# Placing the odd groups' kernels from GpSimd's queue, and moving additions, tables and evictions around it

## The chip, the cores and the metric

One NeuronCore of one Trainium2 chip runs the whole program. The metric is device time in microseconds of one execution; the median of three runs is used. Each engine (TensorE = PE, VectorE = DVE, ScalarE = ACT, GpSimd = POOL, SyncE = SP) works through its own queue in order; semaphores order the engines among each other.

## What is computed

```python
x = x + L0_ffn(L0_cond(x, cond_512, ...), ...)
x = x + L1_ffn(L1_cond(x, cond_512, ...), ...)
```

`x` has 64 samples of 32 channels by 512. `cond` is four convolution layers (same, upsample, same, downsample) whose kernels are scaled per sample by a style vector and normalised. `L0_ffn` sends each of 2048 rows to 4 of 16 experts (gated, 512 to 256 to 512) and adds a shared expert; `L1_ffn` is a base product of 512 by 512, to which a sum of 2 of 8 low-rank experts is added:

```python
out = einsum(zw, Wd) + (silu(x @ Sg.T) * (x @ Su.T)) @ Sd.T        # L0, zw = silu(g)*u*weight
result = einsum('bnd,od->bno', x, W_base) + b_base + delta         # L1
```

## The kernel before

The 64 samples make 16 groups (`NG`) of four samples, 128 rows each, worked in 8 pairs (`NB`). The four layers are folded into one composite convolution per sample, so each group has its own composite kernel. For a group g, `back2`, `back1`, `back0` (TensorE) and `a3`, `a2`, `a1`, `a0` (ScalarE the high half, VectorE the low half of each fp32 number) make a compact kernel; `place_kernel(eng, c, g)` (L388 ff., its DMAs are line L401) spreads it with eight DMAs of 80 KB into the `composite` tile; `apply(pe, c, g)` then waits for `s_placed` and runs the convolution, 30 products. There are two buffers of each, for even and odd g.

First stage (c = 0). TensorE's loop i over the pairs does, in this order: `back2` of the next pair, `apply` of group 2i, `back1`, turning the rows of the pair before, `back0`, `apply` of group 2i+1, the gate's products of pair i-1, `back0`, and the ranks of pair i-2 (`ranks`, L1153 to L1156), from which VectorE (`place_rows`) makes the rows' slots in the experts' lists (`slot`, L1570). GpSimd's `scatters(i - 2)` waits for these slots and then issues eight indirect DMAs (L2044), four for each group, which send the rows to their experts. Even groups' kernels are placed from SyncE's queue, which also loads `x` (`load_x`) and saves rows (`keep_crow`); odd groups' ones, from group 3 on, from ScalarE's queue:

```python
for i in range(NB):                       # ScalarE, L943 ff.
    ...
    if 0 < i < NB:
        place_kernel(act, 0, 2 * i + 1)
```

GpSimd also splits the experts' weight packages into high and low halves (`split_piece`, L1991 and L1994), loads them (`load_pack`, L1985 and L1987), and in the first loops does package 0 in four pieces.

Then come 16 tiles of the shared expert (`shared_tiles`), with the routing plan in VectorE's gaps, and 79 tiles of the experts (`tiles`), a loop over pairs of tiles on each engine. `plan_results` and `plan_results_rows` (L1713 to L1726) make `yslot`, the rows at which each token later finds its four results; they stand behind the first two pairs.

Second stage (c = 1). The compact kernels of all groups are made while GpSimd gathers the four results of each token (`gather(g)`, L2102) and VectorE adds them up (`combine(g)`, L1827). `x1` so made is saved, loaded back as the convolution's input (`load_x1`) and as the residual (`residual(g)`), to which GpSimd adds the base bias (`add_bias(g)`, L2085); `result(u)` (L1895) adds the residual to the products. Even groups' kernels are placed from SyncE, odd ones from GpSimd, in queue order with the gathers and bias additions. The exact sums at the rows' ends (`ends_sums` on TensorE, `ends_evict` on VectorE, four steps 0 to 3) are made for four groups at a time; `edges_p` (L877) is what the last step leaves.

Of the kernel before, what the change touches and what calls it, by code (L numbers as in the profile page):

```python
# [56 lines left out]
def build(nc, a, out):  # L57
# [6 lines left out]
    with ctx:  # L64
# [343 lines left out]
        def _(sp):  # L408
# [37 lines left out]

            load_x(1)
            load_x(2)
            for u in range(2):
                place_kernel(sp, 0, u)  # L450
            sp.wait_ge(s_fw[1], 1)
# [78 lines left out]
            for g in range(EARLY_SUMS):  # L530
                summed(g)
                if g < 2:
                    load_x1(g)
                if g == 0:
                    place_kernel(sp, 1, 0)
                if g == 6:
                    load_x1(2)
                    load_x1(3)
            for i in range(NB + 2):
                if i + 1 < NB:  # L540
                    place_kernel(sp, 1, 2 * i + 2)
                for u in range(2):
                    if 0 <= 2 * i - 2 + u < NG:
                        residual(2 * i - 2 + u)
                for u in range(2):
                    if 0 <= 2 * i - 4 + u < NG:
                        store_out(2 * i - 4 + u)
                if 2 * i + 4 < NG:
                    load_x1(2 * i + 4)
                for g in SUMS.get(i, ()):  # L550
                    summed(g)
                if 2 * i + 5 < NG:
                    load_x1(2 * i + 5)
# [351 lines left out]
        def _(act):  # L905
# [35 lines left out]
            for i in range(NB):  # L941
                n = i + 1
                if n < NB:  # L943
                    a2_high(act, n)
                if n + 1 < NB:
                    a3_high(act, n + 1)
                if 0 < i < NB:
                    place_kernel(act, 0, 2 * i + 1)
                if n < NB:
                    x_high(act, 0, 2 * i + 2)  # L950
                    a1_high(act, n)
                conv_rows(act, 0, 2 * i)
                if i > 0:
                    for u in range(2):
                        xt_high_of(act, 0, 2 * i - 2 + u)
                if n < NB:
                    a0_high(act, 0, 2 * n)
                    x_high(act, 0, 2 * i + 3)
                conv_rows(act, 0, 2 * i + 1)
                if i > 0:  # L960
                    gate_tanh(i - 1)
                if n < NB:
                    a0_high(act, 0, 2 * n + 1)
            for u in range(2):
                xt_high_of(act, 0, NG - 2 + u)
            gate_tanh(NB - 1)
            out_scales(act, 1)

# [108 lines left out]

            act.activation(warm[:, 1:2], ident[:, 0:1], ACT.Exp)
            for k in range(-2, NB):
                n = NB + k  # L1080
                if k + 2 < NB:
                    a2_high(act, n + 2)
                if k + 3 < NB:
                    a3_high(act, n + 3)
                if 0 <= k + 1 < NB:
                    a1_high(act, n + 1)
                if k >= 0:
                    for u in range(2):
                        a0_high(act, 1, 2 * k + u)
                if k in (4, 5):  # L1090
                    x_high(act, 1, k - 4)
# [20 lines left out]
        def _(pe):  # L1112
# [62 lines left out]
            demods(1)  # L1175
            bias_sums(pe, 1, 0)
            for i in range(NB):
# [5 lines left out]
                if i == 0:  # L1183
                    bias_sums(pe, 1, 1)
                apply(pe, 0, 2 * i)
                if i == 0:
                    bias_sums(pe, 1, 2)
                if i == 1:
# [12 lines left out]
                if n < NB:  # L1201
                    back0(pe, 2 * n)
                apply(pe, 0, 2 * i + 1)
                if i > 0:
                    gate(i - 1)
# [232 lines left out]
        def _(dve):  # L1438
# [161 lines left out]
            scales(1)  # L1600
            bias_evict(dve, link, 1, 0)
            dve.wait_ge(s_gate_in, 96)
# [4 lines left out]
            for i in range(NB):  # L1607
                n = i + 1
                logits, choose, _ = routing[i - 1]
                if n < NB:  # L1610
                    a2_low(dve, n)
                if i == 0:
                    bias_evict(dve, link, 1, 1)
                if n + 1 < NB:
                    a3_low(dve, n + 1)
                if n < NB:
                    x_low(dve, 0, 2 * i + 2)
                    if i == 0:
                        bias_evict(dve, link, 1, 2)
                    a1_low(dve, n)  # L1620
                if i > 0:
# [7 lines left out]
                if n < NB:  # L1629
                    a0_low(dve, 0, 2 * n + 1)  # L1630
                if i > 1:
                    routing[i - 2][2](3, (224, 480))
# [143 lines left out]

            def tiles(h0, n, between=()):
                def pair(h):
                    xt_low(h + 1, 0)
                    zt_low(h, 0)  # L1780
                    gated(h, 1)
                    xt_low(h + 1, 1)
                    zt_low(h, 1)
                    gated(h + 1, 0)
# [3 lines left out]
                gated(h0, 0)  # L1788
                for k, part in enumerate(between):
                    pair(h0 + k)  # L1790
                    part()
                with dve.Fori(len(between), n - 1) as i:
                    pair(h0 + i)
                h = h0 + n - 1
                xt_low(h + 1, 0)
# [124 lines left out]
            for i in range(NB + 2):  # L1920
# [18 lines left out]
                if 0 < i <= NB:  # L1939
                    weigh()  # L1940
                for n, g in enumerate(SUMS.get(i, ())):
                    combine(g)
                    if n == 0 and i in ENDS:
                        ends_evict(dve, link, ENDS[i], 3)
                if i in ENDS and i not in SUMS:
                    ends_evict(dve, link, ENDS[i], 3)
                if 0 < i <= NB:
# [7 lines left out]
        def _(pool):  # L1955
# [56 lines left out]
            load_pack(0)  # L2012
            load_pack(1)
            pool.wait_ge(s_edges, 1)
            pool.wait_ge(s_bias_step, 8)
# [6 lines left out]
            def early_piece(k):  # L2022
# [5 lines left out]
                if n == PIECES - 1:  # L2028
                    pool.wait_ge(s_pk, 2 * m + 2)
                    load_pack((2, 5, 3)[m])  # L2030

# [16 lines left out]

            for i in range(NB - 1):
                for u in range(2):  # L2050
                    if 2 * i + u < EARLY_PACKS * PIECES:
                        pool.wait_ge(s_xl[0], 2 * i + 3 + u)
                        early_piece(2 * i + u)
                if i > 1:
                    scatters(i - 2)
            for i in (NB - 3, NB - 2):
                scatters(i)
            pool.wait_ge(s_conv[0], NG)
            load_pack(4)
            scatters(NB - 1)  # L2060
# [45 lines left out]
            for g in range(EARLY_SUMS + 2):  # L2106
                gather(g)
                if g == 3:
                    place_kernel(pool, 1, 1)
            for i in range(NB + 1):  # L2110
                if 2 * i + 3 < NG:
                    place_kernel(pool, 1, 2 * i + 3)
                for g in SUMS.get(i, ()):
                    if g + 2 < NG:
                        gather(g + 2)
                if i > 0:
                    for u in range(2):
                        add_bias(2 * i - 2 + u)

# [75 lines left out]
```

## Time and profile before

| | us |
|---|---|
| median of 3 runs | 999.08 |
| lowest, highest | 996.26, 1002.24 |
| the profiled execution | 1002.32 |
| its span, first to last instruction | 1000.5 |
| first stage, about | 0 to 228 |
| shared tiles, about | 228 to 324 |
| expert tiles, about | 324 to 736 |
| second stage, about | 736 to 1000 |

The mean granted clock of TensorE is 0.932 of full speed. How to read the rows further down: a timeline gives start, duration and what an engine did, with the idle time just before it and what ended that. PE is a product, PEld its weight load, ACTq and SPq are DMA issues of these queues. The chain of waits is followed back from the last instruction; what stands in it had nothing beside it that was later.

### The profile page before, as it was taken

The numbers are of one execution on the slowest core, as the hardware profiler recorded it, in microseconds if no ns is written. First come the engines' busy times: TensorE is split into PE (matmuls) and PEld (weight loads), VectorE is DVE, ScalarE is ACT, GpSimd is POOL, SyncE is SP. The second block draws the span as 40 slices with busy tenths as digits, with TensorE's granted clock in tenths as the row PEclk, the third lists the DMA queues.
The fourth block names the chain that finished last, engine by engine and source line by source line (L and its number), as shares of the span: only waits on it lengthen the run. The fifth ranks groups of instructions, "written<-read, shape, count | busy, mean of one in ns | idle before, by whom it ended". The sixth has DMA issues, their size and how long they took to land.

```text
span 1000.5 us, 17408 instructions
## 1 busy us (share of the span) xinstructions
PE 885.8 (89%) x4998; PEld 761.6 (76%) x4999; DVE 462.9 (46%) x1348; ACT 351.3 (35%) x923; POOL 476.3 (48%) x456
## 2 busy tenths in 40 slices
PE   4878698978998989999969999999969769788997
PEld 4878688977776767777757777777758768787996
DVE  6824344443574542323212323323249876665655
ACT  2424335333222323333323343433334332222331
POOL 4424054446488861529699990000028674532541
PEclk9779799877999989999989999999999989888999
DMA  7296688977998656547667733343449799865651
GB/s 170 65 260 163 187 275 256 287 231 245 310 327 233 189 147 168 154 119 201 200 184 200 207 105 105 105 106 105 144 129 253 261 276 272 241 183 140 166 157 63
DMA packets 117441, 189.86 MB, mean 190 GB/s; under 512 B 19728, under 2 KB 59664, under 8 KB 117008
## 3 DMA queue, kind: packets, MB, share of 16 engines
q1 hardware_dynamic: 67264, 79.76, 30.3%
q0 software_dynamic: 24288, 75.81, 25.9%
q10 hardware_dynamic: 25840, 33.70, 9.7%
q8 instruction: 24, 0.39, 0.2%
q14 instruction: 25, 0.20, 0.1%
HBM read 108.66 MB, written 59.57 MB: 168 GB/s over the span
## 4 chain that ended last, share of the span: by engine, by line
PE 57%; DVE 7%; POOL 6%; DMA 4%; issue 2%; ACT 1%; ACTq 1%; SPq 1%; POOLq 0%; DVEq 0%
PE bank L715 45%; PE bank L1231 4%; POOL gath L2102 2%; PE bank L725 2%; PE bank L1249 2%; DMA x_tile<-in_x 2%; DMA gath<-tile_y,yslot 2%; POOL pack L1994 1%; POOL composite L401 1%; PE bank L833 1%; PE bank L733 1%; DVE csum L1827 1%; DMA composite<-kernels1a 1%; POOL pack L1991 1%; DVE A L664 1%
## 5 line engine op out<-in xcount | busy, mean ns | idle before, releaser
L715 PE MATMUL bank<-pack,xT 128*128 (+1 forms) x1332 | 364.8, 414 | 19.6 <-POOL pack L1994 8.6
L715 PEld LDWEIGHTS bank<-pack,xT 128*128 128x128 f32 x1332 | 242.0, 193 | 65.7 <-issue 11.5
L715 PE MATMUL bank<-pack,zT 128*128 (+1 forms) x570 | 151.0, 400 | 13.1 <-DVE zT L1736 13.1
L715 PE MATMUL bank<-xin,composite 128*128 128x256 f32 x960 | 136.4, 305 | 21.6 <-DMA composite<-kernels 14.7
L1731 DVE TENSOR_TENSOR xT<-bank,xT 128x512 fp32r<-128x512 f32 x95 | 65.5, 691 | 193.1 <-ACT xT L973 193.0
L715 PEld LDWEIGHTS bank<-xin,composite 128*128 128x128 f32 x960 | 132.3, 217 | 24.6 <-DMA composite<-kernels 16.9
L715 PEld LDWEIGHTS bank<-pack,zT 128*128 128x128 f32 x570 | 104.7, 189 | 44.8 <-issue 16.2
L725 PE MATMUL bank<-A,back_taps 128*128 128x224 f32 (+2 forms) x720 | 111.4, 312 | 23.2 <-DVE A L664 21.2
L725 PEld LDWEIGHTS bank<-A,back_taps 128*128 128x128 f32 x720 | 103.5, 204 | 26.8 <-DVE A L664 23.5
L2044 POOL DMA_INDIRECT sorted_x<-prow,slot x64 | 62.4, 976 | 74.7 <-DVE slot L1570 45.6
L1994 POOL TENSOR_TENSOR pack<-rawp,pack 128x1552 fp32r<-128x1552 f32 (+1 forms) x28 | 92.2, 3292 | 3.2
L2102 POOL DMA_INDIRECT gath<-tile_y,yslot x64 | 68.7, 1073 | 33.7 <-DVE csum L1827 14.7
L1741 DVE TENSOR_TENSOR z<-bank,sg 128x256 f32<-128x256 f32 x95 | 40.3, 424 | 86.2 <-ACT sg L983 86.2
L988 ACT ACTIVATE ty<-bank 128x512 f32<-128x512 f32 x79 | 47.2, 597 | 92.3 <-PE bank L715 92.3
L973 ACT ACTIVATE xT<-bank 128x512 fp32r<-128x512 f32 x95 | 56.4, 596 | 64.8 <-ACT ty L988 35.1
L1991 POOL CAST pack<-rawp 128x1552 fp32r<-128x1552 f32 (+1 forms) x28 | 39.0, 1391 | 72.4 <-PE bank L715 34.9
L983 ACT ACTIVATE sg<-bank 128x256 f32<-128x256 f32 x95 | 36.5, 384 | 102.9 <-PE bank L715 100.5
L2089 POOL MEMSET ends_x<- 128x64 f32 x4 | 0.4, 156 | 135.3 <-PE bank L715 135.3
L636 ACT ACTIVATE crow<-bank,out_scale 128x254 f32<-128x254 f32 x64 | 32.4, 558 | 86.5 <-PE bank L715 78.8
L978 ACT ACTIVATE zT<-bank 128x256 fp32r<-128x256 f32 x95 | 36.5, 384 | 69.8 <-PE bank L1249 65.7
L1231 PE MATMUL bank<-con,tin 128*128 128x128 f32 x380 | 60.0, 282 | 0.0
L1231 PEld LDWEIGHTS bank<-con,tin 128*128 128x128 f32 x380 | 45.2, 143 | 18.8 <-issue 11.5
(297 smaller groups left out, 1138.7 us busy)
## 6 DMA issues: line engine op xcount, KB each, us to landing
tin<-sorted_x SPq DMA_DIRECT2D x79, 256.0 KB, 3.1
tile_y<-ty ACTq DMA_DIRECT2D x79, 256.0 KB, 3.6
rawp<-in_packs POOLq DMA_DIRECT2D x53, 256.0 KB, 5.3
rawp<-in_packs POOLq DMA_DIRECT2D x12, 528.0 KB, 7.4
composite<-kernels SPq DMA_DIRECT2D x72, 80.0 KB
raw<-in_packs POOLq DMA_DIRECT2D x20, 256.0 KB, 6.0
composite<-kernels ACTq DMA_DIRECT2D x56, 80.0 KB
xrow<-in_x SPq DMA_DIRECT2D x16, 256.0 KB, 4.1
```

Of the source, the lines that this page charges most:

```text
L715: mm = pe.matmul(dst, lhs(p), rhs(q), start=start and k == 0, stop=stop and k == n - 1)
L725: mm = pe.matmul(dst, lhs(p), rhs(q), start=k == 0, stop=k == n - 1, skip_group_check=True)
L973: act.activation(xT[:, u, 0, :, :].rearrange("p c t -> p (c t)"), bank[6 + u][:, :], ACT.Copy)\
L978: act.activation(zT[:, u, 0, :, :].rearrange("p c t -> p (c t)"), bank[2 + u][:, 0:I0], ACT.Copy)\
L988: act.activation(ty[:, u, :], bank[4 + u][:, :], ACT.Copy).then_inc(s_ty, 1)
L1231: mm = pe.transpose(bank[6 + u][:, j * P:(j + 1) * P], tin[:, u, j * P:(j + 1) * P], ident)
L1731: tt(xT[:, u, 1, :, :].rearrange("p c t -> p (c t)"), bank[6 + u][:, :], xT[:, u, 0, :, :].rearrange("p c t -> p (c t)").bitcast(F), SUB). ...
L1741: tt(z[:, u, :], bank[u][:, I0:GU], sg[:, u, :], MUL).then_inc(s_tz, 1)
L1991: pool.tensor_copy(pack[:, place(m), 0, cols], raws[RAW[m]][:, cols]).then_inc(s_pk_hi, 1)
L1994: ins = pool.tensor_tensor(pack[:, place(m), 1, cols], raws[RAW[m]][:, cols], pack[:, place(m), 0, cols].bitcast(F), SUB)
L2044: pool.indirect_dma_start(out=xs, out_offset=bass.IndirectOffsetOnAxis(ap=slot[:, g, k:k + 1], axis=0), in_=prow[:, u, :], in_offset=None) ...
L2102: pool.indirect_dma_start(out=gath[:, u, k, :], out_offset=None, in_=ys, in_offset=bass.IndirectOffsetOnAxis(ap=yslot[:, g, k:k + 1], axis ...
```

## The change

First stage: the placements of odd groups leave ScalarE's queue for GpSimd's, ahead of the loop's package pieces and scatters; group 1's goes from SyncE to GpSimd too. SyncE places group 0 ahead of the load of group 2. The load of package 2 moves behind the stage. `out_scales(act, 1)` moves from the stage's end into loop 2; the second stage's bias sums and their evictions move some places later in loop 0.

Expert tiles: the two parts of the result plan move from the first two pairs of tiles to the last two in the loop, into the middle of a pair.

Second stage: residuals and bias additions of groups 0 and 1 come early, bias additions stand ahead of placements and gathers, group 3's placement ahead of gather 10, group 2's one position earlier in SyncE's queue; the last eviction of the ends stands ahead of the combinations; the load of the exponential's table comes later.

```diff
@@ sync
             load_x(1)
+            place_kernel(sp, 0, 0)
             load_x(2)
-            for u in range(2):
-                place_kernel(sp, 0, u)
...
                 if g == 6:
                     load_x1(2)
                     load_x1(3)
+                    for u in range(2):
+                        residual(u)
+                if g == EARLY_SUMS - 2:
+                    place_kernel(sp, 1, 2)
             for i in range(NB + 2):
-                if i + 1 < NB:
+                if 0 < i < NB - 1:
                     place_kernel(sp, 1, 2 * i + 2)
                 for u in range(2):
-                    if 0 <= 2 * i - 2 + u < NG:
+                    if 1 < i <= NB:
                         residual(2 * i - 2 + u)
@@ scalar
-                if 0 < i < NB:
-                    place_kernel(act, 0, 2 * i + 1)
...
+                if i == 2:
+                    act.wait_ge(s_bias_step, 8)
+                    out_scales(act, 1)
...
             gate_tanh(NB - 1)
-            out_scales(act, 1)
...
-            act.activation(warm[:, 1:2], ident[:, 0:1], ACT.Exp)
             for k in range(-2, NB):
...
+                if k == 0:
+                    act.activation(warm[:, 1:2], ident[:, 0:1], ACT.Exp)
@@ tensor
             demods(1)
-            bias_sums(pe, 1, 0)
             for i in range(NB):
...
                 if i == 0:
-                    bias_sums(pe, 1, 1)
+                    bias_sums(pe, 1, 0)
                 apply(pe, 0, 2 * i)
                 if i == 0:
-                    bias_sums(pe, 1, 2)
+                    bias_sums(pe, 1, 1)
...
                 apply(pe, 0, 2 * i + 1)
+                if i == 0:
+                    bias_sums(pe, 1, 2)
@@ vector
-            def tiles(h0, n, between=()):
-                def pair(h):
+            def tiles(h0, n, amid):
+                def pair(h, part=None):
                     xt_low(h + 1, 0)
                     zt_low(h, 0)
                     gated(h, 1)
+                    if part:
+                        part()
                     xt_low(h + 1, 1)
                     zt_low(h, 1)
                     gated(h + 1, 0)
...
-                for k, part in enumerate(between):
-                    pair(h0 + k)
-                    part()
-                with dve.Fori(len(between), n - 1) as i:
+                with dve.Fori(0, n - 1 - len(amid)) as i:
                     pair(h0 + i)
+                for k, part in enumerate(amid):
+                    pair(h0 + n - 1 - len(amid) + k, part)
...
-                for n, g in enumerate(SUMS.get(i, ())):
+                if i in ENDS:
+                    ends_evict(dve, link, ENDS[i], 3)
+                for g in SUMS.get(i, ()):
                     combine(g)
-                    if n == 0 and i in ENDS:
-                        ends_evict(dve, link, ENDS[i], 3)
-                if i in ENDS and i not in SUMS:
-                    ends_evict(dve, link, ENDS[i], 3)
@@ gpsimd
             load_pack(0)
             load_pack(1)
+            place_kernel(pool, 0, 1)
...
                     pool.wait_ge(s_pk, 2 * m + 2)
-                    load_pack((2, 5, 3)[m])
...
             for i in range(NB - 1):
+                if i > 0:
+                    place_kernel(pool, 0, 2 * i + 1)
                 for u in range(2):
                     if 2 * i + u < EARLY_PACKS * PIECES:
                         pool.wait_ge(s_xl[0], 2 * i + 3 + u)
                         early_piece(2 * i + u)
                 if i > 1:
                     scatters(i - 2)
+            place_kernel(pool, 0, NG - 1)
             for i in (NB - 3, NB - 2):
                 scatters(i)
             pool.wait_ge(s_conv[0], NG)
+            load_pack(2)
             load_pack(4)
...
                 gather(g)
                 if g == 3:
                     place_kernel(pool, 1, 1)
+                if g == EARLY_SUMS:
+                    for u in range(2):
+                        add_bias(u)
+                    place_kernel(pool, 1, 3)
             for i in range(NB + 1):
-                if 2 * i + 3 < NG:
+                if i > 1:
+                    for u in range(2):
+                        add_bias(2 * i - 2 + u)
+                if i > 0 and 2 * i + 3 < NG:
                     place_kernel(pool, 1, 2 * i + 3)
                 for g in SUMS.get(i, ()):
                     if g + 2 < NG:
                         gather(g + 2)
-                if i > 0:
-                    for u in range(2):
-                        add_bias(2 * i - 2 + u)
```

On GpSimd, first stage, from the last piece of package 0 on, this stood before (`prow` is a group's rows read back, `sorted_x` the experts' lists):

```order
L1994 TENSOR_TENSOR pack_49<-rawp_54,pack_49 128x776 [waits pack_high]
L1985 DMA rawp_54<-in_packs 64x2x512 [waits pack_ready]
L1985 DMA rawp_54<-in_packs 64x2x512 x3
L1987 DMA rawp_54<-in_packs 128x1056
L2038 DMA prow_97<-token_x 128x512 [waits crow_saved0]
L2038 DMA prow_97<-token_x 128x512 [waits crow_saved1]
L2044 DMA sorted_x<-prow_97,slot_109 34816x512 [waits slots_ready,scatter_rows_in0]
L2044 DMA sorted_x<-prow_97,slot_109 34816x512 x3
L2044 DMA sorted_x<-prow_97,slot_109 34816x512 [waits scatter_rows_in1]
L2044 DMA sorted_x<-prow_97,slot_109 34816x512 x3
L2038 DMA prow_97<-token_x 128x512 [waits scattered0,crow_saved0]
```

And now, at the same place:

```order
L1999 TENSOR_TENSOR pack_49<-rawp_54,pack_49 128x776 [waits pack_high]
L401 DMA composite_55<-kernels0_140 32x5x128 [waits a0_ready,pack_ready,conv_bank0]
L401 DMA composite_55<-kernels0_140 32x5x128 x7
L2043 DMA prow_97<-token_x 128x512 [waits crow_saved0]
L2043 DMA prow_97<-token_x 128x512 [waits crow_saved1]
L2049 DMA sorted_x<-prow_97,slot_109 34816x512 [waits slots_ready,scatter_rows_in0]
L2049 DMA sorted_x<-prow_97,slot_109 34816x512 x3
L2049 DMA sorted_x<-prow_97,slot_109 34816x512 [waits scatter_rows_in1]
L2049 DMA sorted_x<-prow_97,slot_109 34816x512 x3
L401 DMA composite_55<-kernels0_140 32x5x128 [waits conv_bank0,a0_ready]
L401 DMA composite_55<-kernels0_140 32x5x128 x7
L2043 DMA prow_97<-token_x 128x512 [waits scattered0,crow_saved0]
```

The package's load is gone from here, and eight placement DMAs stand ahead of each pair's scatters and behind the pair before's; the pattern repeats up to group 15.

On GpSimd, second stage, from the gathers of groups 4 and later on, this stood before (four DMAs a gather):

```order
L2102 DMA gath_155<-tile_y,yslot_90 128x512 x28
L401 DMA composite_55<-kernels1a_141 32x5x128 x8
L2102 DMA gath_155<-tile_y,yslot_90 128x512 x8
L401 DMA composite_55<-kernels1a_141 32x5x128 x8
L2102 DMA gath_155<-tile_y,yslot_90 128x512 x8
L2085 TENSOR_TENSOR res_158<-res_158,bb_114 128x512 x2
L401 DMA composite_55<-kernels1a_141 32x5x128 x8
```

And now:

```order
L2111 DMA gath_155<-tile_y,yslot_90 128x512 x24
L2094 TENSOR_TENSOR res_158<-res_158,bb_114 128x512 x2
L401 DMA composite_55<-kernels1a_141 32x5x128 x8
L2111 DMA gath_155<-tile_y,yslot_90 128x512 x12
L401 DMA composite_55<-kernels1a_141 32x5x128 x8
L2111 DMA gath_155<-tile_y,yslot_90 128x512 x8
L2094 TENSOR_TENSOR res_158<-res_158,bb_114 128x512 x2
L401 DMA composite_55<-kernels1a_141 32x5x128 x8
```

Gather 10 now follows the first two additions and group 3's placement, and the additions of groups 2 and 3 stand ahead of group 7's placement.

## Rows read from the trace of the kernel before

**Rows 1.** The page, its first part: busy us (share of the span), instructions of each engine.
```profile
PE 885.8 (89%) x4998; PEld 761.6 (76%) x4999; DVE 462.9 (46%) x1348; ACT 351.3 (35%) x923; POOL 476.3 (48%) x456
```
**Rows 2.** Windows, the first stage's main stretch: start:end, length, then each engine's busy us.
```profile
113.00:216.00 103.00, 93.96 (x691) 91.47 (x690) 44.87 (x180) 43.54 (x135) 43.96 (x49) 0.90 0.81 244
```
**Rows 3.** Timeline of TensorE, first stage: start, us, line, operation, [idle before <- what ended it].
```profile
112.69 5.34 PE L715 MATMUL bank<-xin,composite 128*128 128x256 f32 x30 [7.72 <-DMA composite<-kernels]
...
121.47 0.38 PE L1156 MATMUL bank<-before,con 128*128 128x16 f32 x2
...
132.48 3.88 PE L715 MATMUL bank<-xin,composite 128*128 128x256 f32 x30
...
212.22 3.88 PE L715 MATMUL bank<-xin,composite 128*128 128x256 f32 x30 [1.08 <-DMA composite<-kernels]
```
**Rows 4.** Timeline of ScalarE, the pair of groups 8 and 9.
```profile
151.01 0.66 ACT L613 ACTIVATE xin<-xrow 128x512 fp32r<-128x512 f32 x1 [6.11 <-issue]
```
**Rows 5.** The chain of waits: start, us, what (three stretches of it).
```profile
208.40 3.77 DMA composite<-kernels
...
229.76 0.21 ACT out_scale L622
...
231.95 0.11 ACT out_scale L623
...
248.40 9.98 DMA x_tile<-in_x
...
820.30 5.91 DMA composite<-kernels1a
```
**Rows 6.** Timeline of GpSimd, first stage, and its placement of group 3 in the second.
```profile
95.52 2.37 POOL L1985 DMA_DIRECT2D rawp<-in_packs  x4 [0.30 <-POOL pack L1994]
...
124.32 1.05 POOL L2044 DMA_INDIRECT sorted_x<-prow,slot  x1 [24.79 <-DVE slot L1570]
...
133.39 0.96 POOL L2044 DMA_INDIRECT sorted_x<-prow,slot  x1 [0.30 <-issue]
...
221.57 1.00 POOL L2044 DMA_INDIRECT sorted_x<-prow,slot  x1 [0.93 <-DVE slot L1570]
...
817.42 4.64 POOL L401 DMA_DIRECT2D composite<-kernels1a  x8
```
**Rows 7.** Timeline of TensorE, the second and fourth expert tiles' last products.
```profile
342.35 1.65 PE L715 MATMUL bank<-pack,zT 128*128 x6 [1.49 <-DVE zT L1736]
...
356.73 2.92 PE L715 MATMUL bank<-pack,zT 128*128 x6 [4.22 <-DVE zT L1736]
```
**Rows 8.** Timeline of VectorE, first and late expert tiles, second stage.
```profile
336.59 3.02 DVE L1713 TENSOR_SCALAR plan<-plan 128x16 f32<-128x16 f32 x1
...
348.23 2.21 DVE L1721 TENSOR_TENSOR hot_all<-hot_all,plan 128x1024 f32<-128x1024 f32 x1
350.48 3.38 DVE L1723 CAST slots_f<-slot 128x64 f32<-128x64 int32 x1
...
705.12 0.69 DVE L1731 TENSOR_TENSOR xT<-bank,xT 128x512 fp32r<-128x512 f32 x1 [2.71 <-ACT xT L973]
...
822.66 3.11 DVE L1827 SCALAR_TENSOR_TENSOR csum<-gath,wnow,csum 128x512 f32<-128x512 f32 x4 [2.56 <-DMA gath<-tile_y,yslot]
```
**Rows 9.** Timeline of TensorE, second stage.
```profile
807.83 8.94 PE L715 MATMUL bank<-xin,composite 128*128 128x256 f32 x60
...
826.25 5.27 PE L715 MATMUL bank<-xin,composite 128*128 128x256 f32 x30 [6.84 <-DMA composite<-kernels1a]
...
861.32 5.49 PE L715 MATMUL bank<-pack,xT 128*128 128x512 f32 x12 [5.09 <-DVE yo L1895]
...
884.73 2.79 PE L833 MATMUL bank<-ends_y,fw_again 128*128 128x48 f32 x12 [2.77 <-DVE ends_y L847]
...
905.48 1.97 PE L783 MATMUL bank<-con,crow 128*128 128x128 f32 x8 [4.44 <-DVE edges_p L877]
```
**Rows 10.** The page, costliest groups: xcount | busy us, mean ns | idle before, releaser.
```profile
L2102 POOL DMA_INDIRECT gath<-tile_y,yslot x64 | 68.7, 1073 | 33.7 <-DVE csum L1827 14.7
```

More of the change, by code:

```diff
@@ L1600, in _ @@
             scales(1)
-            bias_evict(dve, link, 1, 0)
             dve.wait_ge(s_gate_in, 96)
@@ L1611, in _ @@
                     a2_low(dve, n)
+                if n + 1 < NB:
+                    a3_low(dve, n + 1)
+                if i == 0:
+                    bias_evict(dve, link, 1, 0)
+                if n < NB:
+                    x_low(dve, 0, 2 * i + 2)
+                    a1_low(dve, n)
                 if i == 0:
                     bias_evict(dve, link, 1, 1)
[L1614 to L1620, printed above, removed]
                 if i > 0:
@@ L1630, in _ @@
                     a0_low(dve, 0, 2 * n + 1)
+                if i == 0:
+                    bias_evict(dve, link, 1, 2)
                 if i > 1:
```

## The prediction

> **What bounds the kernel now.** Read the busy shares first: TensorE is busy 89% of the span [rows 1], so time is won or lost where it waits, stretch by stretch. In the first stage's main stretch it is busy 93.96 of 103 us [rows 2]. The timeline of TensorE there [rows 3] shows the largest wait that is left: 7.72 us before group 5's convolution for its placed kernel. Each pair of groups takes some 20 us: from group 5's convolution at 112.69 to group 15's at 212.22 five pairs pass in 99.5 us. ScalarE's timeline shows a pause in each pair [rows 4]: it sits 6.11 us in the issue of eight placement DMAs. The chain of waits [rows 5] gives the landing of a placement after its last issue, 3.77 us, and GpSimd's timeline [rows 6] the eight scatters of a pair: first at 124.32, last ending at 134.35, 10.0 us of issue, after 24.79 us of waiting for the slots.
>
> **Part 1, the placements on GpSimd: the cycle.** GpSimd runs its queue in order. In loop i it now places group 2i+1 and then scatters pair i-2. That scatter needs slots which exist only after TensorE's ranks at the end of loop i, and those stand behind group 2i+1's convolution. The next placement, of 2i+3, stands behind the ten microseconds of scatters, and loop i+1 needs it in its middle. So a ring closes that was not there before, when ScalarE placed while GpSimd scattered. Once round:
> - convolution to the first scatter: 112.69 to 124.32 [rows 3, 6] = 11.63 us. It holds 5.34 us for thirty products right after a wait; in the last pair they took 3.88, and the way there was 212.22 to 221.57 = 9.35 with one product group fewer. Since TensorE will now wait in each loop, I take 11.6; the low end is 9.35.
> - the eight scatters: 10.0 us [rows 6].
> - the placement: eight issues on GpSimd took 4.64 us in the second stage [rows 6], with 0.3 us ahead.
> - landing: no row shows GpSimd's placements waited for. ScalarE's took 3.77 us, SyncE's 5.91 beside gathers [rows 5]; I take the middle, 4.85. Ends 3.77 and 6.9, the latter with a microsecond for the scatters' data ahead of it in its own queue.
>
> That is 31.4 us instead of 19.9. Before this I must see whether an earlier cover hides it: TensorE's own way from the end of the ranks, 121.85, to the next odd convolution, 132.48, is 10.6 us [rows 3]; the ring's share (2.5 us to the first scatter, 10.0, 4.9, 4.85) is 22 us, so over ten stay open. The ring is passed for groups 7, 9, 11, 13 and 15: 5 x 31.4 - 99.5 = **+57.5 us**. Ends: 5 x 28.0 - 99.5 = +40 and 5 x 33.5 - 99.5 = +68.
>
> The landing is the place to weigh a rule. The row nearest to it is 3.77 us [rows 5]. The Trainium skill, "DMA: Bandwidth & Descriptors", section "Anatomy of one DMA", fits a GpSimd DMA with 2.0 us plus bytes over 436 GB/s, which for 80 KB is an estimate of 2.2 us; by it the ring is 28.8 us and the whole sum below falls by 13 us. No row here shows a landing that short.
>
> **Part 2, up to group 5.** The load of package 2, issued at 95.52 [rows 6], shared the DMA engines with ScalarE's placement of group 5, and TensorE waited 7.72 us; the load now comes after the stage. Group 5's placement follows the fourth piece of package 0, so it starts where that load started, 95.5; plus 4.64 plus 4.85 it lands at 105.0, against 112.69: -7.7. The placement of group 0 ahead of a load, and the later bias sums, may start the first convolution up to 4 us sooner, but group 1's placement now queues behind two packages; I add -1.3. **-9 us**, ends -12 and 0.
>
> **Part 3, the hand-over.** `out_scales(act, 1)` leaves the chain, where it lasted from 229.76 to 232.06 [rows 5]: **-2.5 us** (ends -3.3 and 0). In loop 2, where it goes, it stands beside the ring's wait. Package 2 is now loaded together with package 4 during the shared tiles. There the chain waited 9.98 us for a residual tile [rows 5] while one package was in flight; a second one behind it in the same queue lengthens this by a part only: **+3 us**, ends 0 and +10. Package 2 itself is split long after.
>
> **Part 4, the routing tables.** `plan_results` and its rows move from the first two pairs of expert tiles to the last two. They cost TensorE waits of 1.49 and 4.22 us, and 2.92 us for six products which took 1.65 after the short wait [rows 7], 7 us in all. One small operation in each part took 3.02 and 3.38 us on VectorE [rows 8], while GpSimd was splitting packages; GpSimd has none to split at the end. At the new place VectorE has 2.71 us free after the gate [rows 8]; an estimate from the same rows is that the first part, 4.4 us with the 3.02, fits without them, and the second, which began at 348.23 and was over before TensorE went on at 356.73, is left with about 4 us and overruns by 1. **-6 us**, ends -8 and 0. GpSimd's clearing of the composite tile waits for this now, but ends before the last tile.
>
> **Part 5, the second stage.** The stalls aimed at [rows 9]: 5.09 us for the output row, whose bias stood behind gathers 13 and 14 and is now added much earlier (with the slow products after it, twelve in 5.49 us against twice 1.65, -7); 2.77 us at 884.73, the same for groups 2 and 3 (-5 with what follows); 4.44 us for the edges, now evicted ahead of a combination (-7 with what follows); 6.84 us for group 2's placement, whose issue ended at 820.30 [rows 5] and which may now start when group 0's convolution ends, half of the way from 807.83 to 816.77 (-3). A new one stands against them: group 3's placement, with two additions, comes ahead of gather 10, and it waits for group 1's convolution, which ended at 816.77 [rows 9]. Gather 10 ended where that placement began, 817.42, and the placement took 4.64 us [rows 6]; now the gather starts behind it, at 822.4, and with four issues of 1.07 + 0.3 us [rows 10] ends at 827.9, ten later. VectorE's combination of it began at 822.66 after a wait [rows 8], and behind it stand the lower halves that TensorE asks for at 831.5, when group 2's convolution ends [rows 9]: those slip to about 838.5, +7, and +2 for slow products. Later loops pay some 0.7 us each for additions ahead of placements, +2. **-11 us**, ends -22 and +5.
>
> **Sum.** +57.5 - 9 - 2.5 + 3 - 6 - 11 = +32 us on the profiled execution's 1002.32 us: 1034. That execution lies 3.2 us over the median of the three runs, 999.08; taken off, **1031 us**. A measurement of this kernel can tell some 0.5% from no change, 994 to 1004.
>
> **Rivals.**
> - *The ring does not bind* (other side). If GpSimd reaches each placement before TensorE asks for it, the first stage only loses ScalarE's 6.11 us pauses and the late package: the pairs' 19.9 us shrink towards TensorE's busy share of them, 19.9 x 93.96 / 103 = 18.2 [rows 2]; at 18.5, five times -1.4 = -7, and -9 - 7 - 2.5 + 3 - 6 - 11 = -32.5: **967 us**. It decides at 10 us: the way from ranks through scatters and placement to its landing would have to be no longer. For it: GpSimd is idle half of the span [rows 1]. Against it: the scatters alone are 10.0 us, and the queue's order has no way round. Chance 0.08. The Trainium skill, "DMA: Bandwidth & Descriptors", section "Issuing engines are not separate DMA queues", says that spreading DMAs over issuing engines saves only the sequencer's time; read alone, that leads here, to a gain of ScalarE's issue time.
> - *The ring at its short end*, 28 us: the sum falls by 17, **1014 us**. For it: the quickest rows. Against: they belong to an engine that did not wait. Chance 0.10.
> - *The second stage pays and the packages collide*: +5 instead of -11, +10 instead of +3: **1054 us**. For it: gather 10's delay is as sure as the gains are. Against: four separate stalls are taken away. Chance 0.14.
> - That the placements do not move is ruled out by the order of GpSimd's instructions.
>
> **How the numbers follow.** The forecast, the ring at about 31 us, gets 0.68; its terms' ends, taken together as independent, give about 18 us to either side. Low 1008 takes in most of the short ring, high 1052 reaches towards the last rival; left out are the rival at 967, a part of that at 1054 and the tails, together 2 in 10. Faster by over 0.5%: 0.08 (the first rival); within: 0.05 (low tails of forecast and short ring); slower: 0.87.
>
> **What would show it.** Right: five waits of TensorE of about 10 us each before odd convolutions 7 to 15, ended by placements; scatters directly followed by eight placement DMAs on GpSimd; groups 7 to 15 some 31 us apart; no 7.72 us wait at group 5; no plan operations of 3 us after the first expert tiles; a wait of 7 to 10 us near the second stage's group 2, and none for the output row after it. Wrong: odd convolutions still 20 us apart, or placements landing under 3 us after their last issue, or a first stage that ends less than 25 us later.

## The result, and the profile after

The changed kernel takes **1042.3 us** (median of 4; 1032.8 to 1049.3) against 998.5 us of the kernel before on the same chip: ratio **1.040, 95% interval 1.032 to 1.048**. 1031 was predicted. The profiled execution is the longest of the four and counts as slow, 1049.3 us (the others took 1032.8 to 1043.9), so a few us of what is compared below belong to it alone. Its span is 1047.3 us (before: 1000.5), at a mean granted clock of 0.901 (before 0.932).

The page, busy shares and the group of the convolutions (the kernel before had 21.6 us of waits in this group):

```profile
PE 897.9 (86%) x4998; PEld 774.0 (74%) x4999; DVE 462.3 (44%) x1348; ACT 351.6 (34%) x923; POOL 513.4 (49%) x520
...
L718 PE MATMUL bank<-xin,composite 128*128 128x256 f32 x960 | 140.2, 312 | 68.2 <-DMA composite<-kernels 66.8
```

TensorE does the same 4998 instructions, and the waits for a placed kernel grew by some 50 us. The timeline of TensorE shows where, to be set beside [rows 3]; the last row is the first long turn of taps in the second stage, that is, of the products with `back_taps` with which its compact kernels are made:

```profile
71.69 5.71 PE L718 MATMUL bank<-xin,composite 128*128 128x256 f32 x30 [10.66 <-DMA composite<-kernels]
...
94.17 6.31 PE L718 MATMUL bank<-xin,composite 128*128 128x256 f32 x30 [5.59 <-DMA composite<-kernels]
...
113.31 3.79 PE L718 MATMUL bank<-xin,composite 128*128 128x256 f32 x30
...
140.87 5.29 PE L718 MATMUL bank<-xin,composite 128*128 128x256 f32 x30 [6.81 <-DMA composite<-kernels]
151.49 3.77 PE L718 MATMUL bank<-xin,composite 128*128 128x256 f32 x30
169.99 5.99 PE L718 MATMUL bank<-xin,composite 128*128 128x256 f32 x30 [9.95 <-DMA composite<-kernels]
...
199.67 6.44 PE L718 MATMUL bank<-xin,composite 128*128 128x256 f32 x30 [9.80 <-DMA composite<-kernels]
...
230.09 6.58 PE L718 MATMUL bank<-xin,composite 128*128 128x256 f32 x30 [10.12 <-DMA composite<-kernels]
...
258.94 5.90 PE L718 MATMUL bank<-xin,composite 128*128 128x256 f32 x30 [13.87 <-DMA composite<-kernels]
...
786.55 6.71 PE L728 MATMUL bank<-A,back_taps 128*128 128x384 f32 x27 [3.51 <-DVE A L667]
```

Odd groups wait before each convolution from 7 to 15, even ones (151.49) do not. Group 5, which waited 7.72 us before, waits no more, yet starts no sooner: groups 1 and 3 now wait 10.66 and 5.59 us ahead of it. GpSimd's timeline, to be set beside [rows 6], has one turn of the ring:

```profile
54.05 4.62 POOL L401 DMA_DIRECT2D composite<-kernels  x8
...
182.20 1.01 POOL L2049 DMA_INDIRECT sorted_x<-prow,slot  x1 [13.80 <-DVE slot L1575]
...
191.51 0.96 POOL L2049 DMA_INDIRECT sorted_x<-prow,slot  x1 [0.30 <-issue]
192.47 4.64 POOL L401 DMA_DIRECT2D composite<-kernels  x8
```

It waits 13.80 us for the slots, scatters, and places in the same moment as the last scatter ends; 199.67 follows from it. In four stretches (from the rows above, [rows 3] and the same turn of taps, which began at 741.11 before):

| stretch | before | after | difference | predicted |
|---|---|---|---|---|
| start to group 5's convolution | 112.7 | 113.3 | +0.6 | -9 |
| group 5's to group 15's (ring) | 99.5 | 145.6 | +46.1 | +57.5 |
| to the second stage's turn of taps | 528.9 | 527.6 | -1.3 | -5.5 |
| from there to the end | 259.4 | 260.8 | +1.4 | -11 |
| sum | 1000.5 | 1047.3 | +46.8 | +32 |

In the second stage (TensorE first, then GpSimd and VectorE; beside [rows 6, 8, 9]):

```profile
866.15 3.89 PE L718 MATMUL bank<-xin,composite 128*128 128x256 f32 x30 [1.36 <-DMA composite<-kernels1a]
...
882.75 1.52 PE L836 MATMUL bank<-ends_x,fw_again 128*128 128x48 f32 x6 [12.70 <-DVE xT L707]
```
```profile
862.81 4.64 POOL L401 DMA_DIRECT2D composite<-kernels1a  x8 [0.80 <-PE bank L718]
867.76 1.03 POOL L2111 DMA_INDIRECT gath<-tile_y,yslot  x1 [0.30 <-issue]
```
```profile
877.39 3.11 DVE L1834 SCALAR_TENSOR_TENSOR csum<-gath,wnow,csum 128x512 f32<-128x512 f32 x4 [11.26 <-DMA gath<-tile_y,yslot]
```

Group 2's wait fell from 6.84 to 1.36 us. Then TensorE waits 12.70 us for lower halves (`xT`), which stand behind a combination that waits for gather 10, and that stands behind the first two additions and group 3's placement. The additions wait too, for their residual rows, but end just as group 1's convolution frees the placement:

```profile
859.49 2.53 POOL L2094 TENSOR_TENSOR res<-res,bb 128x512 f32<-128x512 f32 x2 [5.50 <-DMA res<-x_rows]
```

### The profile page after: what moved, and what is told of

It is laid out like the page before. It is cut to its first block, busy times and chain, and to the rows that moved or that the text cites. A ratio compares the mean times of both kernels' runs of the same rounds, so it can differ in the third digit from the quotient of the medians.

```text
span 1047.3 us, 17409 instructions
## 1 busy us (share of the span) xinstructions
PE 897.9 (86%) x4998; PEld 774.0 (74%) x4999; DVE 462.3 (44%) x1348; ACT 351.6 (34%) x923; POOL 513.4 (49%) x520
## 4 chain that ended last, share of the span: by engine, by line
PE 66%; POOL 11%; DVE 10%; DMA 7%; issue 4%; ACT 1%; ACTq 0%; SPq 0%; POOLq 0%; DVEq 0%
PE bank L718 50%; PE bank L1236 4%; PE bank L728 3%; POOL composite L401 3%; POOL sorted_x L2049 3%; DMA composite<-kernels 3%; DVE csum L1834 2%; PE bank L836 2%; DMA x_tile<-in_x 2%; PE bank L736 2%; PE bank L1254 2%; POOL pack L1999 2%; PE bank L737 1%; DMA gath<-tile_y,yslot 1%; POOL gath L2111 1%
## 5 line engine op out<-in xcount | busy, mean ns | idle before, releaser
L718 PE MATMUL bank<-xin,composite 128*128 128x256 f32 x960 | 140.2, 312 | 68.2 <-DMA composite<-kernels 66.8
L718 PEld LDWEIGHTS bank<-xin,composite 128*128 128x128 f32 x960 | 136.4, 223 | 70.1 <-DMA composite<-kernels 68.1
L2049 POOL DMA_INDIRECT sorted_x<-prow,slot x64 | 64.8, 1012 | 113.9 <-DVE slot L1575 79.7
L2087 POOL MEMSET composite<- 128x5120 f32 x1 | 4.4, 4382 | 124.2 <-DVE yslot L1732 124.2
```

What stands on the lines that cost most here:

```text
L718: mm = pe.matmul(dst, lhs(p), rhs(q), start=start and k == 0, stop=stop and k == n - 1)
L2049: pool.indirect_dma_start(out=xs, out_offset=bass.IndirectOffsetOnAxis(ap=slot[:, g, k:k + 1], axis=0), in_=prow[:, u, :], in_offset=None) ...
```

## The experiments

The table has, for each kernel, its four stretches from the profiled execution (bounded as above), its median and the ratio to the kernel before.

| kernel | to gr. 5 | 5 to 15 | to taps | to end | median us | ratio (95%) |
|---|---|---|---|---|---|---|
| before | 112.7 | 99.5 | 528.9 | 259.4 | 998.5 to 1002.5 | 1 |
| after | 113.3 | 145.6 | 527.6 | 260.8 | 1042.3 | 1.040 (1.032, 1.048) |
| e1_order | 112.7 | 102.0 | 523.6 | 255.0 | 993.7 | 0.989 (0.981, 0.997) |
| e2_act | 103.8 | 100.7 | 527.7 | 255.2 | 978.6 | 0.974 (0.967, 0.981) |
| e3_pool_only | 116.7 | 151.1 | 527.3 | 258.4 | 1054.1 | 1.048 (1.039, 1.056) |
| e4_stage2_only | 111.9 | 100.7 | 526.6 | 258.6 | 996.6 | 0.993 (0.990, 0.997) |
| e5_group1_first | 104.0 | 144.2 | 525.9 | 256.1 | 1032.0 | 1.026 (1.017, 1.034) |
| e7_plan_only | 110.9 | 101.1 | 521.1 | 265.9 | 992.4 | 0.989 (0.982, 0.995) |
| e11_all_act | 102.0 | 99.7 | 518.1 | 244.6 | 969.0 | 0.968 (0.963, 0.973) |
| e12_all_pool | 101.3 | 101.5 | 523.0 | 241.3 | 971.5 | 0.971 (0.966, 0.977) |
| e13_act_pack2_early | 110.0 | 101.0 | 520.4 | 245.1 | 971.3 | 0.968 (0.963, 0.973) |
| e14_pack2_late | 104.0 | 99.2 | 533.3 | 258.4 | 997.7 | 0.997 (0.993, 1.001) |
| e15_rows_ahead | 103.5 | 99.7 | 521.2 | 241.2 | 967.1 | 0.969 (0.966, 0.973) |
| e16_stage2_gather10 | 110.8 | 102.4 | 531.9 | 238.7 | 985.4 | 0.989 (0.982, 0.997) |

A stretch that an edit does not touch differs by some us between executions: "to taps" is 526.6 to 531.9 in before, e3, e4 and e16.

**The ring: order alone (e1_order).** The changed kernel, scatters behind the next placement:

```diff
-                if i > 1:
-                    scatters(i - 2)
+                if i > 2:
+                    scatters(i - 3)
             place_kernel(pool, 0, NG - 1)
-            for i in (NB - 3, NB - 2):
+            for i in (NB - 4, NB - 3, NB - 2):
```

> The changed kernel with the scatters of each pair one turn later on GpSimd, so that they stand behind the next placement and not ahead of it; the same instructions, another order. Theory of the ring: the odd convolutions of groups 7 to 15 are again 19 to 21 us apart, TensorE's waits of some 10 us ahead of them are gone, and the time falls from 1042 by about 5 x 10 = 50 to 985 to 1000 us. Rival: placements are slow on GpSimd because their data share its queue with the scatters' data, whatever the order: the odd convolutions stay 26 us or more apart and the time stays over 1020 us.

Measured: 993.7 us; the five pairs take 102.0 us instead of 145.6. No odd convolution from 7 to 15 waits any more; even ones wait up to 4.07 us (TensorE's timeline, of this kernel), and GpSimd's timeline says how full its queue is:

```profile
188.30 5.18 PE L718 MATMUL bank<-xin,composite 128*128 128x256 f32 x30 [4.07 <-DMA composite<-kernels]
```
```profile
120.97 4.53 POOL L401 DMA_DIRECT2D composite<-kernels  x8 [11.53 <-DVE kernels L667]
125.49 1.10 POOL L2043 DMA_DIRECT2D prow<-token_x  x2
130.84 1.05 POOL L2049 DMA_INDIRECT sorted_x<-prow,slot  x1 [4.25 <-DMA prow<-token_x]
...
141.62 4.63 POOL L401 DMA_DIRECT2D composite<-kernels  x8 [0.83 <-issue]
```

From placement to placement 20.65 us pass, 4.25 of them waiting for the token rows: GpSimd's turn is as long as TensorE's. The same instructions in another order give back 44 of the 46 us, so the ring is shown, and the rival of slow placements on GpSimd has fallen.

**The ring alone on the kernel before (e3_pool_only).**

```diff
-                if 0 < i < NB:
-                    place_kernel(act, 0, 2 * i + 1)      # ScalarE
...
+                if i > 0:
+                    place_kernel(pool, 0, 2 * i + 1)     # GpSimd, ahead of scatters(i - 2)
...
+            place_kernel(pool, 0, NG - 1)
```

Group 1's placement moves too, from SyncE to GpSimd behind the first two package loads.

> The kernel before with only the odd groups' placements moved to GpSimd (group 1's behind the first two packages, the others ahead of the scatters as in the change). Ring: +45 to +58 us over before, so 1043 to 1057 us, the whole of what the change cost. Rival, that the loss comes from several parts together: under 1030 us.

Measured: 1054.1 us, ratio 1.048; group 7 waits like this, and the pairs take 151.1 us:

```profile
147.04 6.40 PE L714 MATMUL bank<-xin,composite 128*128 128x256 f32 x30 [10.21 <-DMA composite<-kernels]
```

This one part costs all that the change lost, and a little more. The ring's stretch is 144 to 151 us in the three kernels that have the ring (the changed one, this and e5) and 99 to 102 us in all others.

**Everything but the ring (e2_act).** Odd placements back to ScalarE, group 1's to SyncE (the diff above reversed on the changed kernel).

> The changed kernel with the odd groups' placements given back (group 1 to SyncE, the others to ScalarE), all other parts kept. By the terms of the prediction the parts other than the ring bring -9 - 2.5 + 3 - 6 - 11 = -25 us, so 973 us, of which the -9 may fall to a few since group 1 is placed by SyncE again. By the trace of the changed kernel they bring about nothing: the second stage +1.4, hand-over and experts -1.3, so 995 to 1001 us.

Measured: 978.6 us, ratio 0.974, some 24 us below before (the profiled execution took 989.2). So the other parts do bring about what the terms said, and my reading of the changed kernel's trace, that they bring nothing, was wrong. Group 5 starts at 103.8 instead of 113.3, as SyncE places group 1 again; the ring had not hidden these 9 us, group 1's placement had (e5). Which stretches give the rest, the one profiled execution does not show. The second stage keeps its wait of 12.34 us for lower halves.

**Group 1's placement (e5_group1_first).**

```diff
+            place_kernel(pool, 0, 1)
             load_pack(0)
             load_pack(1)
-            place_kernel(pool, 0, 1)
```

> The changed kernel with group 1's placement ahead of the loads of the first two packages in GpSimd's queue instead of behind them. Theory: the placement that queues behind 77 KB packages is why the term of part 2 (-9 us up to group 5) did not come; so TensorE's 10.66 us wait before group 1 goes, the first convolutions up to group 5 come 5 to 9 us sooner (group 5 at 104 to 108 instead of 113.3), the ring behind them stays, and the time falls to 1033 to 1037 us. Rival: group 3's placement, which stands behind GpSimd's splitting of the package, holds the start of the ring anyway: group 5 stays at 112 to 114 and the time at 1042.

Measured: 1032.0 us. TensorE's timeline:

```profile
72.21 5.95 PE L718 MATMUL bank<-xin,composite 128*128 128x256 f32 x30 [5.77 <-DMA composite<-kernels]
85.80 5.36 PE L718 MATMUL bank<-xin,composite 128*128 128x256 f32 x30 [2.88 <-DMA composite<-kernels]
...
104.01 3.78 PE L718 MATMUL bank<-xin,composite 128*128 128x256 f32 x30
```

A package is four loads of 256 KB and one of 528 KB, not the 77 KB of the expectation. Group 1 no longer waits; waits of 5.77 and 2.88 us remain before groups 2 and 3, and group 5 starts 9.3 us sooner. The ring behind it stays (144.2).

**Package 2's load alone (e14_pack2_late).**

```diff
                     pool.wait_ge(s_pk, 2 * m + 2)
-                    load_pack((2, 5, 3)[m])
...
             pool.wait_ge(s_conv[0], NG)
+            load_pack(2)
             load_pack(4)
```

> The kernel before with only the load of package 2 moved behind the last convolution of the first stage, next to package 4's. Prediction's terms: the 7.72 us wait before group 5's placement goes (-7.7) and two packages share the hand-over (+3): about 994 us by the terms against 998.5, group 5's convolution at 104 to 106 in place of 112.7. Rival: the wait before group 5 is ScalarE's own lateness and stays: group 5 at 111 to 113, and the time 999 to 1005 us.

Measured: 997.7 us, where the terms said 994. Group 5 starts at 104.0 without a wait, 8.7 us sooner, so the first term came as sized. "To taps" is 4.4 us longer; on the chain of waits the residual tile's transfer [rows 5] takes 13.05 us in place of 9.98, which is the size of the second term, but 4.4 us is less than the 5.3 us by which this stretch differs among kernels that leave it alone, so that term is not shown. In all 0.997 (0.993 to 1.001): no difference from before that these runs can tell.

**The routing tables alone (e7_plan_only).** The move of `plan_results` and `plan_results_rows` to the last two pairs, on the kernel before.

> The kernel before with only the routing tables' move from the first two pairs of expert tiles to the last two. Prediction's term: -6 us (ends -8 and 0), from waits of 1.49 and 4.22 us and 1.3 us of slower products that go away: 992.5 us. Rival: the operations are as long at the new place and TensorE waits there instead: 998 us, waits of over 3 us in the last two pairs.

Measured: 992.4 us, ratio 0.989. "To taps" is 7.8 us shorter. VectorE's timeline at the new place, to be set beside [rows 8]:

```profile
699.04 0.17 DVE L1713 TENSOR_SCALAR plan<-plan 128x16 f32<-128x16 f32 x1
...
710.20 0.20 DVE L1723 CAST slots_f<-slot 128x64 f32<-128x64 int32 x1
```

The two operations take 0.17 and 0.20 us where they took 3.02 and 3.38, and TensorE waits for neither part. The 6.5 us that this execution then lost in the second stage ("to end" 265.9) lie in a stretch that the edit does not touch. TensorE's larger waits there are those of before; its busy time grew by 4.7 us (225.4 against 220.7), at a granted clock of 0.87 against 0.90 in the stretch's first half and 0.92 against 0.93 in its second. Why the clock was lower is open.

**The second stage alone (e4_stage2_only), then with gather 10 ahead (e16_stage2_gather10).** On the kernel before, the change's second stage; then in it:

```diff
-                if g == EARLY_SUMS:
-                    for u in range(2):
-                        add_bias(u)
-                    place_kernel(pool, 1, 3)
+            place_kernel(pool, 1, 3)          # behind all early gathers
+            for u in range(2):
+                add_bias(u)
```

> The kernel before with only the second stage's part of the change (residual rows, additions of the bias, the second stage's placements and the edges' evictions earlier). Prediction's term: -11 us, 987 us. By the trace of the changed kernel: a wait of 9 to 13 us for the lower halves near group 2 takes the gain back, -2 to +3 us, 996 to 1002 us, with no wait for the output row and none for the edges after it.

> The kernel before with only the second stage's part, and in it group 3's placement and the first additions behind gather 10. The part as changed gave 0.9934 of before, with a wait of 10.38 us for the lower halves. Theory: that wait with its slow products ate some 10 us of the gain, so 8 to 12 us less: 984 to 989 us, and a second stage of 245 to 250 us from its first long turn of taps to the end, against 259.4 before. Rival: other waits take its place: 994 to 997 us.

The first gave 996.6 us (0.993) with a wait of 10.38 us for lower halves, the second 985.4 (0.989), without that wait. Their "to end" stretches are 258.6 and 238.7 us against 259.4: by the profiled executions the part is worth 20 us, and one order in it takes nearly all of that back. The medians differ by 11 us, though the first's interval lies inside the second's; e2 and e11, which differ by the same edit alone, differ by 9.6 us, with intervals that overlap from 0.967 to 0.973. What decides is the stretch itself: it is 238.7 to 245.1 us in the five kernels that have the second stage with gather 10 ahead, and 255.0 to 260.8 in the five that have it without. The edit moves the additions and the placement together; which of the two delays the gather more was not separated.

**A better version (e11_all_act, e12_all_pool, e13_act_pack2_early, e15_rows_ahead).** e11 is e2 with gather 10 ahead. e12 is e1 with gather 10 ahead, group 1's placement ahead of the package loads and group 3's ahead of the splitting. e13 is e11 with package 2's load back inside the first stage. e15 is e12 with this:

```diff
+                if i > 2:
+                    rows_in(i - 3)          # the pair's token rows, before in scatters
                 if i > 1:
                     place_kernel(pool, 0, 2 * i + 1)
```

> The second run of this study (odd placements from ScalarE and SyncE, all else as in the change) with group 3's placement and the first additions of the bias behind gather 10 and not ahead of it. Theory: the wait of 12.34 us for the lower halves goes, with slow products behind it, while group 3's placement still lands before its convolution: 8 to 14 us less than that run's 978.6, so 965 to 971 us. Rival: group 3's placement then lands too late and the wait only changes its name: 976 to 980 us.

> The changed kernel with three orders of GpSimd's queue mended: scatters behind the next placement, group 1's placement ahead of the package loads and group 3's ahead of the splitting of the package, group 3's in the second stage behind gather 10. From the first run's 993.7: -8 to -14 for gather 10 and -6 to -12 for the first groups, so 968 to 980 us. If GpSimd's placements cost nothing against ScalarE's, it comes within 4 us of the kernel with ScalarE's; if the scatters' 10 us still press on them (waits of 2 to 4 us before some even and odd convolutions, as the first run showed), it stays 5 to 12 us above it.

> The fastest kernel so far (odd placements from ScalarE, gather 10 first; 969 us) with the load of package 2 put back behind the last early piece of package 0, inside the first stage. If the load delays group 5's placement, TensorE waits 5 to 8 us before group 5 again and group 15's convolution comes 5 to 8 us later than 201.7; the shared tiles, freed of the double load, give back 3 to 6 us: 969 to 974 us. Rival: the load costs nothing there: the time falls to 964 to 967 us.

> The kernel with the three orders of GpSimd's queue mended (971.5 us), and besides the loads of a pair's token rows issued ahead of the placement instead of ahead of the scatters. In the first run of this study GpSimd's turn of a pair was 20.65 us, 4 of them a wait for those rows, so its queue was as long as TensorE's own turn. If that is what keeps the placements on GpSimd behind those on ScalarE, the waits of 2 to 4 us before groups 8, 10, 12 and 14 shrink, group 15's convolution comes 3 to 8 us sooner than 202.8, and the time is 963 to 969 us. Rival: those waits belong to SyncE's placements of the even groups and stay: 970 to 973 us.

All four come out at 967 to 972 us, 3% below the kernel before, and their intervals overlap: as far as they can tell, who places no longer matters once no placement stands behind scatters that wait for the convolution just before it, and ScalarE's pauses of 6.11 us [rows 4] cost nothing. In e13 group 5 waits 4.01 us again and group 15 comes 9.3 us later than in e11 (5 to 8 expected), but its 971.3 us against 969.0 are not a difference that these runs can tell, and no gain in the shared tiles shows ("to taps" 520.4 against 518.1). e15's time fell in the expected band, yet its mechanism did not hold: the waits before groups 8, 10, 12 and 14 shrank from 12.5 to 9.1 us together, but group 15 starts at 203.2 (e12: 202.8), so the time in the band is luck. GpSimd's timeline of e15 says why:

```profile
126.83 0.58 POOL L2044 DMA_DIRECT2D prow<-token_x  x1
131.33 0.59 POOL L2044 DMA_DIRECT2D prow<-token_x  x1 [3.92 <-DMA sorted_x<-prow,slot]
```

The rows' buffer is free only when the scatters before have landed, so the wait of 4 us only moved. The waits left are for even groups' kernels, as the rival had it: SyncE's eight issues for group 8 run from 124.28 to 130.04, and its convolution starts at 133.61.

## Why the prediction was right, and where not

**Part 1, the ring: right in kind, 11 us too long.** Worked from the five rounds' rows as the one shown above (mean of five): convolution to first scatter 12.0 us (predicted 11.6), scatters 10.2 (10.0), placement 4.6 (4.9), landing after the last issue 2.4 (4.85); 29.1 in all (31.4). The mis-sized term is the landing: 1.5 to 2.9 us, where I took the middle between 3.77 and 6.9 from ScalarE's and SyncE's rows [rows 5]. The estimate of 2.2 us from the Trainium skill ("DMA: Bandwidth & Descriptors", "Anatomy of one DMA") lies near the measured 2.4 us; the rows that I preferred to it belonged to placements of other queues. What I listed as showing the prediction wrong, a landing under 3 us, happened, and the ring bound all the same. The rival in which it does not bind is out (e1, e3).

**Part 2: the step that failed.** -9 was predicted, +0.6 came. The -7.7 for package 2's load was right, as e14 (-8.7) shows. What failed was the -1.3 beside it, a guess at what an earlier start gains and group 1's placement behind two packages costs: its issue ended at 58.67, and TensorE could start on it at 71.69, 13.0 us later, behind the packages' data. Group 3's placement then stood behind the splitting. e5 takes the first of these away and gives the 9.3 us back.

**Parts 3 and 4: right in sum, not each shown.** -5.5 was predicted for this stretch and -1.3 came; in e1, e2, e5, e11, e12 and e15, which have the same parts, it is -1.2 to -10.8, with the changed kernel -5.0 on average. TensorE's wait of 4.03 us for the first shared tile fell to 1.3 in these and stayed in e14 (4.06), which leaves `out_scales` in its place; -2.5 was predicted. e7 shows the tables at -7.8 (predicted -6). The +3 for the two packages is not shown (e13, e14).

**Part 5: both sides there, the balance missed.** The waits of 5.09, 2.77 and 4.44 us [rows 9] are gone. Gather 10 ended 10.4 us after group 1's convolution, where before it ended 0.6 us after it: 9.8 us later, as predicted (ten). But I added the gain at group 2's placement as if it stood apart from the loss: TensorE came 6.9 us sooner to the lower halves (14.8 us after group 1's convolution before, 7.9 now; 5.5 of it is group 2's wait) and waited that much longer for them, 12.70 us instead of 7, and slow products behind the wait cost 6 us where I had put 2. The loss was some 19 us in place of 9, so -11 became +1.4 (e4 alone: -0.8). e16, with the order mended, is 20.7 us shorter in this stretch.

So 1031 and 1042 lie close partly because two errors of opposite sign met: the ring was 11 us too long in the sum, the gains 26 us too large (25.5 predicted, a loss of 0.7 measured). That the forecast came near is in part luck.

## What to carry to other kernels

Before a step is moved to another engine's queue, write down what stands ahead of it there and what that waits for: if it waits for work behind the step's own user, a ring closes, and its period, not the engine's busy share, sets the pace; GpSimd at 48% busy cost 46 us, and a swap in the same queue gave 44 of them back. Gains ahead of a late event do not add to those behind it: time won before a wait is waited again. When a whole change is slower, take its bad part out before the others are judged; here they were worth 24 us, and with gather 10 ahead of a placement 33.

## What the hardware showed that was not expected

VectorE's two operations of 3 us [rows 8] ended within 0.05 us of an operation of GpSimd's with two operands that ran beside each. GpSimd's timeline of the kernel before:

```profile
336.05 3.53 POOL L1994 TENSOR_TENSOR pack<-rawp,pack 128x1552 fp32r<-128x1552 f32 x1
...
349.51 4.30 POOL L1994 TENSOR_TENSOR pack<-raw,pack 128x1552 fp32r<-128x1552 f32 x1
```

These end at 339.58 and 353.81, VectorE's at 339.61 and 353.86, and away from such neighbours the same two take 0.17 and 0.20 us (e7). It fits what the Trainium skill says in "GPSIMD Engine Reference", section "8. Key points": the engine shares its SBUF interfaces with VectorE. Which operand or mode makes VectorE wait was not tried.

Behind each wait of 7 to 14 us the thirty products took 5.29 to 6.58 us, those of even groups 3.77 to 5.00. Over the ring's stretch the granted clock was lower than in the main stretch before [rows 2], 0.78 against 0.90 (windows view of the changed kernel, the two last figures before GB/s being the clock and the DMA share):

```profile
113.00:262.00 149.00, 96.50 (x678) 94.57 (x677) 46.43 (x185) 48.66 (x159) 69.03 (x90) 0.78 0.61 185
```

Yet slow products are a small part of the ring's cost: between group 5's convolution and group 15's TensorE is busy 93.1 us in the changed kernel and 90.5 us before, so some 3 of the 46 us are products and the rest is waiting. At 0.90 too products behind a wait were slow, 5.34 us at group 5 [rows 3].
